# Slot bias carried by a weight row of the logits, and slot sums kept by ScalarE and GpSimd in the middle tiles

**Trace summary.** How to read it: one execution, slowest core, us unless ns; L and a number is a source line. 1 busy time by engine, 2 the same in 40 slices (tenths; PEclk the granted TensorE clock), 3 DMA queues, 4 the chain that set the end, 5 groups by cost and what they waited for, 6 DMA issues and landing times.

```text
span 1049.0 us, 22748 instructions
## 1 busy us (share of the span) xinstructions
PE 953.9 (91%) x8338; PEld 809.2 (77%) x8338; DVE 752.7 (72%) x1095; ACT 483.3 (46%) x768; POOL 459.6 (44%) x375
## 2 busy tenths in 40 slices
PE   7389999999997558799999999999998997999997
PEld 6278888887885346688887888888887756999997
DVE  1746767667663398899998999999998553544442
ACT  1145555555553144565565565566556233333331
POOL 0422222222220077687786787777777341010100
PEclk9689999999998788999999999999999998999999
DMA  9201111111110402223323223323325894776660
GB/s 303 73 21 36 42 42 42 40 41 40 41 33 29 103 10 56 58 79 92 80 61 88 68 67 90 82 60 86 91 62 180 318 410 145 236 224 240 220 201 23
DMA packets 97688, 110.42 MB, mean 105 GB/s; under 512 B 12148, under 2 KB 88980, under 8 KB 91684
## 3 DMA queue, kind: packets, MB, share of 16 engines
q1 hardware_dynamic: 95460, 102.31, 31.7%
q10 hardware_dynamic: 800, 3.74, 1.0%
q0 software_dynamic: 1376, 3.70, 0.9%
HBM read 71.51 MB, written 38.21 MB: 105 GB/s over the span
## 4 chain that ended last, share of the span: by engine, by line
DVE 26%; PE 24%; issue 11%; POOL 3%; ACT 2%; DVEq 0%; DMA 0%; POOLq 0%; ACTq 0%
PE slots_p_turn L1200 15%; DVE slots_dmax L811 6%; DVE slots_csum L800 6%; DVE slots_dsum L845 5%; PE slots_p_sum L1092 3%; DVE slots_disp L816 3%; PE slots_logits L1118 3%; DVE xacc L794 3%; ACT slots_comb L1004 1%; PE slots_logits L1167 1%; POOL slots_comb L929 1%; POOL slots_disp L933 1%; DVE slots_xn L784 1%; DVE slots_xt_lo L828 1%; DVE slots_cmax L839 1%
## 5 line engine op out<-in xcount | busy, mean ns | idle before, releaser
L1092 PE MATMUL slots_p_sum<-slots_x,slots_disp 128*128 128x256 f32 (+1 forms) x928 | 208.1, 382 | 6.1 <-POOL slots_disp L933 6.1
L1092 PEld LDWEIGHTS slots_p_sum<-slots_x,slots_disp 128*128 128x128 f32 (+1 forms) x928 | 174.6, 191 | 31.3 <-POOL slots_disp L933 4.7
L937 POOL TENSOR_TENSOR slots_comb<-slots_comb,slots_csum 128x2048 f32<-128x2048 f32 (+1 forms) x29 | 105.0, 3619 | 66.0 <-DVE slots_csum L802 66.0
L929 POOL TENSOR_TENSOR slots_comb<-slots_comb,slots_cmax 128x1024 f32<-128x1024 f32 (+1 forms) x58 | 112.0, 1949 | 44.1 <-DVE slots_cmax L839 44.1
L933 POOL TENSOR_TENSOR slots_disp<-slots_disp,slots_dsum 128x2048 f32<-128x2048 f32 (+1 forms) x29 | 105.8, 3647 | 0.0
L1004 ACT ACTIVATE slots_comb<-slots_logits 128x512 f32<-128x512 f32 (+1 forms) x116 | 66.1, 598 | 85.3 <-DVE slots_disp L816 85.3
L816 DVE TENSOR_TENSOR slots_disp<-slots_logits,slots_dmax 128x512 f32<-128x512 f32 (+1 forms) x116 | 80.2, 691 | 5.9 <-issue 1.9
L964 POOL DMA_DIRECT2D out<-slots_o x29 | 15.9, 548 | 156.3 <-DVE slots_o L899 156.3
L395 POOL TENSOR_TENSOR attend_stack<-attend_rope_a,attend_rope_b 113x256 f32<-113x256 f32 x64 | 45.3, 729 | 88.9 <-DVE attend_rope_b L350 88.9
L978 ACT ACTIVATE slots_ct<-slots_p_turn 128x512 f32<-128x512 f32 (+1 forms) x116 | 64.1, 580 | 38.7 <-PE slots_p_turn L1083 38.6
L811 DVE TENSOR_REDUCE slots_dmax<-slots_logits 128x16 f32<-128x512 f32 (+1 forms) x116 | 78.8, 679 | 3.3 <-PE slots_logits L1118 1.8
(11 more groups left out here) (132 smaller groups left out, 1973.6 us busy)
## 6 DMA issues: line engine op xcount, KB each, us to landing
combine_t<-slots_ct SPq DMA_DIRECT2D x224, 128.0 KB, 2.4
slots_comb<-combine_t SPq DMA_DIRECT2D x14, 1024.0 KB, 5.6
slots_ct<-combine_t SPq DMA_DIRECT2D x14, 1024.0 KB, 5.8
expert_w<-wexp SPq DMA_DIRECT2D x8, 1024.0 KB, 9.1
slots_disp<-wexp SPq DMA_DIRECT2D x8, 1024.0 KB, 13.4
h<-attend_h_out SPq DMA_DIRECT2D x32, 113.0 KB
slots_h_t<-h SPq DMA_DIRECT2D x28, 128.0 KB, 2.2
slots_x<-h SPq DMA_DIRECT2D x28, 128.0 KB, 2.0
```

The source lines that it names most:

```text
L929: nc.gpsimd.tensor_tensor(m, m, cmax[0:rows, shalf(i)].unsqueeze(2).broadcast_to([rows, SLOTS // 2, EXPERTS]), ALU.subtract).then_inc(csub ...
L937: nc.gpsimd.tensor_tensor(m, m, csum[0:rows, 1].unsqueeze(2).broadcast_to([rows, SLOTS, EXPERTS]), ALU.mult).then_inc(comb_ok, 1)
L1092: last = nc.tensor.matmul(p_sum[u % 2][:, i, :], disp[d][0:rows].rearrange("p n s -> p (n s)")[:, 128 * e:128 * e + 128], x[d][0:rows], st ...
```

**Timings so far.**

| | us |
|---|---|
| median of the runs | 1046.88 |
| the profiled execution's own time | 1050.74 |
| its span in the trace | 1049.0 |
| busy over the span: PE / DVE / ACT / POOL | 953.9 / 752.7 / 483.3 / 459.6 |
| the four bias matmuls of a tile, all 29 tiles (x116) | 54.4, at 469 ns each |
| VectorE's second half of `phi_lo`, in `embed` | 34.96 to 41.58 |
| first loads of `attend` issued at | 42.08 |
| PE idle ahead of the first combine matmul, at 876.08 | 5.11 |
| first combine matmuls, x16 each: the first, the second, the third group | 3.78, 3.13, 2.06 |

**Task.**

```
h = concat([patchify(x) @ tok_W.T + tok_b, txt], axis=1)        # (32, 113, 256)
h = h + attention(layernorm(h))                                 # 16 heads of 16, rope
z = layernorm(h)                                                # no gain, no offset
logits = (z @ phi_w.T + phi_b).reshape(32, 113, 64, 32)         # experts x slots
D, Cw = softmax(logits, axis=3), softmax(logits, axis=2)
X = clip(einsum('tznp,tzd->npd', D, z))                         # slot sums over all 3616 tokens
X = tanh((X - mean(X)) * rsqrt(var(X) + 1e-5))
Y = X @ expert_w + expert_b
out = h + einsum('tznp,npH->tzH', Cw, Y)
```

**Change tried.** The weights of feature 128 are subtracted from those of every other feature, and the row that this frees holds the slot bias: the normalised row has a 257th column of ones, and the second transpose takes columns 129 to 256. The bias matmuls, their rows and their preparation are gone. `phi` is loaded and split in `attend`, in four pieces, by GpSimd and ScalarE, and no longer in `embed`. In tiles 5 to 27 ScalarE copies each unit of slot sums out of PSUM, and GpSimd adds it into `xacc`. At the end of the experts the first two tiles' combine weights are split ahead of the last expert blocks.

```diff
             for n, (_, hi, lo) in enumerate(loads):
                 pool.wait_ge(hi_done, n + 1)
-                part = slice(0, KC // 2) if n == len(loads) - 1 else slice(0, KC)
-                nc.gpsimd.tensor_tensor(lo[:, part], raw[n][:, part], hi[:, part].bitcast(F32),
-                                        ALU.subtract).then_inc(lo_done, 1)
+                nc.gpsimd.tensor_tensor(lo[:], raw[n][:], hi[:].bitcast(F32), ALU.subtract).then_inc(lo_done, 1)
...
-            nc.vector.memset(bias_rows[:].bitcast(F32), 0.0)
-            nc.vector.memset(bias_ones[:].bitcast(F32), 1.0).then_inc(slot_zero_ok, 1)
...
-                if t == tiles - 3:
-
-                    dve.wait_ge(slot_in, 16)
-                    nc.vector.tensor_copy(slot_hi[:], slot_raw[:]).then_inc(slot_hi_ok, 1)
-                    dve.wait_ge(slot_hi_ok, 1)
-                    dve.wait_ge(slot_zero_ok, 1)
-                    nc.vector.tensor_copy(bias_rows[0:1], slot_raw[0:1]).then_inc(slot_ok, 1)
-                    nc.vector.tensor_tensor(bias_rows[32:33], slot_raw[32:33], slot_hi[32:33].bitcast(F32),
-                                            ALU.subtract).then_inc(slot_ok, 1)
-            dve.wait_ge(slot_ok, 2)
-            dve.wait_ge(hi_done, len(loads))
-            _, hi, lo = loads[-1]
-            nc.vector.tensor_tensor(lo[:, KC // 2:KC], raw[-1][:, KC // 2:KC], hi[:, KC // 2:KC].bitcast(F32),
-                                    ALU.subtract).then_inc(half_done, 1)
-            dve.wait_ge(half_done, 1)
...
+            sp.dma_start(phi_drop[:], phi[0:1, 1].broadcast_to([128, E])).then_inc(phi_in, 16)
+            sp.dma_start(phi_raw[:, 0], phi[:, 0]).then_inc(phi_in, 16)
+            sp.dma_start(phi_raw[0:112, 1], phi[1:113, 1]).then_inc(phi_in, 16)
+            sp.dma_start(phi_raw[112:127, 1], phi[113:128, 1]).then_inc(phi_in, 16)
+            sp.dma_start(phi_raw[127:128, 1], slot_bias).then_inc(phi_in, 16)
...
+                if isinstance(b, int) and -2 <= b < PIECES - 2:
+
+
+                    pool.wait_ge(phi_in, 80)
+                    i = b + 2
+                    rows = slice(0, 128 if i < PIECES // KC else 127)
+                    part = slice(i * KC * E // PIECES % E, i * KC * E // PIECES % E + KC * E // PIECES)
+                    nc.gpsimd.tensor_tensor(piece(phi_raw, i)[rows], piece(phi_raw, i)[rows], phi_drop[rows, part],
+                                            ALU.subtract).then_inc(phi_sub_ok, 1)
+                if isinstance(b, int) and -1 <= b < PIECES - 1:
+
+                    pool.wait_ge(phi_hi_ok, b + 2)
+                    nc.gpsimd.tensor_tensor(piece(phi_lo, b + 1), piece(phi_raw, b + 1), piece(phi_hi, b + 1).bitcast(F32),
+                                            ALU.subtract).then_inc(phi_lo_ok, 1)
...
+                if isinstance(b, int) and -1 <= b < PIECES - 1:
+
+                    act.wait_ge(phi_sub_ok, b + 2)
+                    nc.scalar.activation(piece(phi_hi, b + 1), piece(phi_raw, b + 1), ACT.Copy).then_inc(phi_hi_ok, 1)
...
+        def own_sums(t):
+
+
+            return static(t) and (t <= TG or t == LAST)
...
+            for i in range(2):
+                nc.vector.memset(xn[i][:, C:C + 1], 1.0)
...
                 dve.wait_ge(sum_ok, val(s + 1))
-                if static(s) and s < UNITS:
+                if s < UNITS:
                     nc.vector.tensor_copy(part, p_sum[u % 2][:]).then_inc(acc_ok, 1)
                 else:
+                    dve.wait_ge(acc_ok, s)
+                    dve.wait_ge(add_ok, s - UNITS + 1)
                     nc.vector.tensor_tensor(part, p_sum[u % 2][:], part, ALU.add).then_inc(acc_ok, 1)
...
-                for s, u in sums(t, c):
+                for s, u in sums(t, c) if own_sums(t) else []:
...
-                keep_sum(FINAL + u, u)
-                dve.wait_ge(acc_ok, FINAL + u + 1)
+                dve.wait_ge(sum_ok, FINAL + u + 1)
+                dve.wait_ge(add_ok, min(FINAL - UNITS + u + 1, FINAL - 2))
+                nc.vector.tensor_tensor(part, p_sum[u % 2][:], part, ALU.add).then_inc(last_ok, 1)
+                dve.wait_ge(last_ok, u + 1)
...
+            def low_weights(n, c, rows):
                 dve.wait_ge(hi_ok, val(n + 1))
                 wait_for(dve, mm_ok, n - 1)
                 nc.vector.tensor_tensor(lo[c % 2][:, :, 0:rows], raw[c][:, :, 0:rows], hi[c % 2][:, :, 0:rows].bitcast(F32),
                                         ALU.subtract).then_inc(lo_ok, 1)
+
+            scale(UNITS - 1)
+            for i in range(2 * UNITS - 8, EB):
+                add_bias(i)
+                if i >= EB - 4 and i % 2:
+                    low_weights((i - EB + 3) // 2, (i - EB + 3) // 2, 128)
+
+            def low_part(n, turn, c, rows):
+                if not static(n) or n >= 2:
+                    low_weights(n, c, rows)
...
+            def add_sum(s, u):
+
+                pool.wait_ge(acc_ok, val(s + 1))
+                pool.wait_ge(add_ok, val(s - UNITS + 1))
+                part = xacc[:, 2 * u:2 * u + 2, :]
+                nc.gpsimd.tensor_tensor(part, part, part_sum[u % 2][:], ALU.add).then_inc(add_ok, 1)
...
+                if units:
+                    add_sum(*units[0])
                 if live:
...
+                    if units:
+                        add_sum(*units[1])
...
+            def keep_sum(s, u):
+
+
+                act.wait_ge(sum_ok, val(s + 1))
+                act.wait_ge(acc_ok, val(s))
+                act.wait_ge(add_ok, val(s - 1))
+                nc.scalar.activation(part_sum[u % 2][:], p_sum[u % 2][:], ACT.Copy).then_inc(acc_ok, 1)
...
+                        if units and b == 1:
+                            keep_sum(*units[0])
...
                     keep_quarter(t - 1, (c + 1) % 2, half(-1), 1)
+                    if units:
+                        keep_sum(*units[1])
...
+            def high_weights(n, turn, c, rows):
+                act.wait_ge(w_ld[c], val(16 * (turn + 1)))
+                if static(n) and n < 2:
+                    act.wait_ge(sum_ok, FINAL + UNITS)
+                wait_for(act, mm_ok, n - 1)
+                nc.scalar.activation(hi[c % 2][:, :, 0:rows], raw[c][:, :, 0:rows], ACT.Copy).then_inc(hi_ok, 1)
...
                 if m + 2 < UNITS:
                     tanh(m + 2)
+                else:
+
+                    high_weights(m + 2 - UNITS, 0, m + 2 - UNITS, 128)
...
-                    last = nc.tensor.transpose(p_turn[0][:, k, 0:nrows], xn[(c + 1) % 2][0:nrows, 128 * k:128 * k + 128],
+                    last = nc.tensor.transpose(p_turn[0][:, k, 0:nrows], xn[(c + 1) % 2][0:nrows, 129 * k:129 * k + 128],
...
-                    nc.tensor.matmul(out_b, bias_ones[:, 0:nrows], bias_rows[:, cols], start=True, stop=False)
                     for i, (a, wt) in enumerate(((xt_hi, phi_hi), (xt_hi, phi_lo), (xt_lo, phi_hi))):
                         for k in range(KC):
-                            last = nc.tensor.matmul(out_b, a[:, k, 0:nrows], wt[:, k, cols], start=False,
+                            last = nc.tensor.matmul(out_b, a[:, k, 0:nrows], wt[:, k, cols], start=i == 0 and k == 0,
```

More of the change, by code:

```diff
@@ L74, in head_of, with embed @@
     return 8 * (g // 2) + 2 * j + g % 2
-def embed(nc, patches, wt, bias_row, emb, loads, identity, ident, slot_bias_row, bias_rows, bias_ones):
+def embed(nc, patches, wt, bias_row, emb, loads, identity, ident):
     tiles = BATCH * PATCHES // 128
@@ L89, in embed @@
         raw = [sb(f"raw{n}", list(hi.shape)) for n, (_, hi, _) in enumerate(loads)]
-        slot_raw, slot_hi = sb("slot_raw", [64, E]), sb("slot_hi", [64, E], F32R)
         acc = [ctx.enter_context(nc.psum_tensor(f"embed_acc{i}", [128, C], F32)) for i in range(BANKS)]
@@ L93, in embed @@
         w_in, b_in = [sem("tok_w_in0"), sem("tok_w_in1")], sem("tok_b_in")
-        ident_in, slot_in = sem("ident_in"), sem("slot_in")
-        slot_zero_ok, slot_hi_ok, slot_ok = sem("slot_zero_ok"), sem("slot_hi_ok"), sem("slot_ok")
+        ident_in = sem("ident_in")
         raw_in = [sem(f"raw_in{n}") for n in range(len(loads))]
-        hi_done, lo_done, half_done = sem("hi_done"), sem("lo_done"), sem("half_done")
+        hi_done, lo_done = sem("hi_done"), sem("lo_done")
         mm_done, emb_ready, emb_out = sem("emb_mm"), sem("emb_ready"), sem("emb_out")
@@ L119, in _ @@
             act.wait_ge(px_in[tiles - 2], 16)
-            act.dma_start(slot_raw[:], slot_bias_row.broadcast_to([64, E])).then_inc(slot_in, 16)
             act.dma_start(ident[:], identity).then_inc(ident_in, 16)
@@ L157, in _, with attend @@
                 nc.vector.tensor_tensor(emb_sb[:, t], acc[t % BANKS][:], bias[:], ALU.add).then_inc(emb_ready, 1)
-                if t == tiles - 3:
-                    dve.wait_ge(slot_in, 16)
-                    nc.vector.tensor_copy(slot_hi[:], slot_raw[:]).then_inc(slot_hi_ok, 1)
-                    dve.wait_ge(slot_hi_ok, 1)
-                    dve.wait_ge(slot_zero_ok, 1)
```

(58 more changed lines are left out.)

**Forecast.** The prediction took TensorE and VectorE to bind the middle tiles together, with GpSimd third after the change. Middle tiles 12.5, start 3, tiles up to 4 3 and end 2 sum to 20.5 us saved: 1026.5 us, between 1012 and 1040.

**Outcome.** New time over old: 0.9732, so faster.

The changed kernel takes 1017.9 us in the median (1016.9 to 1022.24, four runs), against 1046.64 us before (four runs): a ratio of 0.9732, 95% interval 0.9701 to 0.9763, or 28.7 us less. The profiled execution took 1022.24 us with a span of 1020.6 us; it is the slowest of the four, some 4 us above the others, as the profiled execution before (1050.74 us) lay some 4 us above its median.

The account below looks back on a forecast made before the run.

Parts of the forecast that it names:

- the middle tiles: 23 tiles: each falls from 15.35 us to 14.8 us with GpSimd as third binding engine, 12.5 us saved.
- the end: Ahead of the combine product: TensorE's 5.11 us gap shrinks, splits moved ahead delay the last expert blocks; 2 us saved.
- the start: Attention starts about 7 us earlier without the phi split in embed, about 4 us given back; 3 us saved.
- the tiles up to 4: These tiles wait on the logits and each gets about 1 us shorter, 3 us saved in all.
- the give-back: First steps of attention: 3 MB of phi loads ahead of the next image loads, and GpSimd's eight pieces, cost about 4 us.
- The other side: Middle tiles: GpSimd's addition takes 2.25 us, 16.3 us a tile, kernel about 1062 us; chance of slower by over 0.3%: 0.08.

**Why the prediction was right in its direction and low in its size.**

The main cause is what was forecast: in the middle tiles TensorE and VectorE were both full, and the change relieved both. The page of before had it in one window of 100 us (TensorE busy for 100.00, VectorE for 97.73), and the runs showed it. A tile there took 15.34 us before and 14.61 after. With a dummy matmul put back for each bias matmul, TensorE was at 100.00 again, a tile at 15.39 us, and the kernel 18.6 us slower than the changed one; with only the additions put back on VectorE, VectorE was at 97.70, a tile at 15.34 us, and the kernel 19.3 us slower; with both put back it was 20.7 us slower, not 38. Either half of the change alone leaves the period of a tile where it was; together they are worth about 20 of 28.7 us.

The forecast was 20.5 us and the traces' difference is 28.4. Its four terms missed in both directions: the middle tiles gave 20.6 us in place of 12.5, the end 5.1 in place of 2, the start 1.7 in place of 3, the tiles up to 4 gave 0.9 in place of 3. That the sum lies no further off is partly luck.

Point by point, in the order of the forecast:

- *A middle tile falls from 15.35 to 14.8 us, 12.5 us in all, GpSimd being the third engine that binds.* The mechanism held, its size was too small. The tile fell to 14.61 us in the mean, which is 22 x 0.73 = 16.0 us. The mis-sized term is GpSimd's addition: 1.4 us was estimated by doubling a 256-column subtraction of 0.73 us, and a fixed part was doubled with it; 512 columns took 1.27 us. GpSimd's 11.8 us of other work plus 2 x 1.27 is 14.3 us, just below TensorE's 14.45. So TensorE sets three tiles in four at 14.45 us, and GpSimd lengthens only the fourth, to about 15.3, with a wait of 0.6 us that TensorE's timeline names. By the Trainium skill, page "GPSIMD Engine Reference", section "Elementwise — side-by-side cycle accounting", a two-input elementwise operation costs GpSimd about 2.6 cycles an element, and by "Specifications" it runs at 1.2 GHz; that is an estimated 1.11 us for 512 columns ahead of a fixed cost, and the trace's 1.27 us fits it.
- *(not in the forecast) The stall at the loop's second round, 3.4 us, goes with the additions.* It was in the trace before as two idle times of VectorE put down to "issue", 1.51 and 1.87 us, and the forecast's sum took every tile as equal: this part was not foreseen. What causes the stall is open. A further 1.2 us came from the last tile, which took 14.69 us before and 13.50 after. 16.0 + 3.4 + 1.2 make the 20.6 us.
- *The start gains 7 us and gives back 4, net 3.* TensorE's first work in attention came 8.1 us earlier (46.79 to 38.66). VectorE's first maximum over the scores came 6.8 us earlier, the fifth only 3.1. At the start of `slots` 0.2 us was left in the profiled execution, and at tile 0's maximum, behind shorter first logits, 1.7 us. The two things named for the give-back are in VectorE's timeline of the changed kernel:

```profile
49.68 0.43 DVE L323 BATCH_NORM_STATS2 attend_stats<-attend_h_in 113x6 f32<-113x256 f32 x1 [4.80 <-DMA attend_h_in<-txt]
...
52.65 0.41 DVE L328 TENSOR_SCALAR attend_xn<-attend_h_in,attend_mv,attend_rstd 113x256 f32<-113x256 f32 x1 [2.28 <-POOL attend_rstd L374]
...
61.27 0.41 DVE L328 TENSOR_SCALAR attend_xn<-attend_h_in,attend_mv,attend_rstd 113x256 f32<-113x256 f32 x1 [4.03 <-POOL attend_rstd L374]
```

  The third image waited 4.80 us for its load, issued behind those of the weights, and two normalisations waited 2.28 and 4.03 us for their row statistics while GpSimd worked on its pieces. The forecast's 4 us was near. What came on top was the clock. The changed kernel's windows near the end of attention:

```profile
core 0: us, PE busy (x) PEld busy (x) DVE busy (x) ACT busy (x) POOL busy (x), PEclk, DMA share, GB/s
307.00:317.00 10.00, 9.93 (x149) 8.32 (x148) 6.14 (x11) 4.96 (x9) 1.42 (x2) 1.00 0.08 26
317.00:322.00 5.00, 3.83 (x76) 2.76 (x74) 1.02 (x3) 3.31 (x6) 0.00 (x0) 0.91 0.13 36
322.00:332.00 10.00, 8.80 (x112) 7.50 (x112) 3.29 (x5) 3.09 (x5) 0.00 (x0) 0.50 0.09 28
```

  TensorE had half its clock (the 1.2 GHz level) from 322 us on, ahead of its last two images; before, the ten microseconds from 320 still had 1.00. In this execution most of the 3.1 us that were left went there. The four kernels of the experiments have the same attention stage as the changed one. In their traces too the clock fell between 320 and 330 us (means of 0.50 to 0.84 there, 0.56 in the changed kernel), `slots` started at 343.46 to 347.59 us (347.94 in the changed kernel, 348.17 before), and tile 0's maximum came 0.9 to 3.3 us sooner than before. So 1.7 us is one draw of a gain that moves by over 2 us from trace to trace. Whether the earlier start causes the earlier fall wasn't isolated.
- *Tiles up to 4 gain 1 us each, about 3.* They gained 0.9 us together. The matmuls are gone there too, but from tile 0 to tile 4 the granted clock was 0.68 to 0.80 after and 0.78 to 0.89 before, so what remained ran slower. With the dummy matmul put back these tiles took 2.2 us more than the changed kernel's; with it put back beside the additions on VectorE, 1.8 us more than with the additions alone. The clock's share wasn't isolated.
- *The end gains 2 us.* It gained 5.1 us; with the two splits late again the stretch was 3.2 us longer in the trace and the kernel 2.8 us slower. The forecast charged the moved splits with delaying the last expert blocks: the combine product started 4.6 us sooner, and the delay cost TensorE two named waits of 0.24 and 0.68 us. The other 2 us of the 5.1 are open; three more traces with the same end took 237.12 to 239.58 us for a stretch of 239.33 in the changed kernel, so they aren't clear of the scatter.
- *The other side: GpSimd's addition takes 2.25 us and the kernel ends at 1062 us.* It didn't happen. The 2.25 us belonged to a subtraction beside VectorE's preparation of the bias rows. From the trace before, and behind the dots from the changed kernel's:

```profile
27.81 2.17 DVE L164 CAST bias_rows<-embed_slot_raw 1x2048 fp32r<-1x2048 f32 x1
28.87 2.25 POOL L133 TENSOR_TENSOR wo_lo<-embed_raw,wo_hi 128x512 fp32r<-128x512 f32 x1
30.02 3.24 DVE L165 TENSOR_TENSOR bias_rows<-embed_slot_raw,embed_slot_hi 1x2048 fp32r<-1x2048 f32 x1
...
26.02 1.26 POOL L129 TENSOR_TENSOR wo_lo<-embed_raw,wo_hi 128x512 fp32r<-128x512 f32 x1
846.68 2.48 POOL L991 TENSOR_TENSOR y_lo<-slots_h_t,y_hi 128x256 fp32r<-128x256 f32 x1 [1.64 <-ACT y_hi L1084]
```

  GpSimd's subtraction began during VectorE's cast and ended at 31.12, 1.14 us behind the cast's end at 29.98: it reads as a wait for the cast and then about its plain time. With that work gone the same subtraction of 512 columns took 1.26 us, and the 46 additions, most of them beside VectorE's reductions, took 1.26 to 1.30 us each. The Trainium skill says in "GPSIMD Engine Reference", section "Specifications", that GpSimd's SBUF interface is shared with VectorE, with contention where VectorE has two SBUF inputs or runs in a 2-port mode. The trace agrees at the end of the experts: a 256-column subtraction of GpSimd that began at 846.68, 0.40 us behind VectorE's split of two SBUF operands, took 2.48 us in place of 0.73. It ended 0.60 us behind the split, and the split itself took its plain 2.28 us.

**What to carry to other kernels.**

Where two engines are both near 100% in the same window, price a change by the one that is relieved least, and expect either half of it alone to leave the period as it was. Then add up the engine that takes the moved work, with a duration of the same shape; doubling a smaller one doubles its fixed part. Before moving elementwise work to GpSimd look at what VectorE runs beside it: next to reductions it cost its plain 1.27 us; next to VectorE's casts and two-operand work in SBUF, whichever of the two began second ended only after the other, so its price was about the rest of the other's instruction on top of its own.

**What the runs showed of the hardware.**

- GpSimd and VectorE delayed one another by turns: the one that began second ended behind the other. GpSimd's 2048-column subtraction at 34.93 us of the trace before took its 4.49 us, and VectorE's, begun at 34.96, took 6.62 us in place of 2.29 and ended 2.16 us behind it. In the changed kernel VectorE's split at 846.28 took 2.28 us and GpSimd's subtraction behind it 2.48 in place of 0.73; the next split, begun while GpSimd was at work, took 2.79 us.
- VectorE's instructions on one partition were enough for that: beside them GpSimd's subtraction of 512 columns on 128 partitions took 2.25 us in place of 1.26.
- A loop's second round can stall an engine once: VectorE stood idle for 2.5 to 3.4 us in the three kernels with the additions in its loop, mostly with no semaphore named, and in none of the three without them. Three packets of the queue that the DMA view calls "q14 instruction" moved around each stall and none at the same place in the kernels without it; what causes the stall wasn't tried.
- The busy share of TensorE hides short waits: with the additions on VectorE it showed 98.27 of 100 us, though its own tiles would have needed 14.45 of 15.34 us. The starts of one group of matmuls, tile by tile, showed it.
